# Half of a weight's low part on GpSimd, and the first loads on two queues

## The diff under test

The low part of the first two of four blocks of w1's first chunk is computed by GpSimd, between the rotation of the first key tile and the reciprocal roots of the second layer norm, with a semaphore of its own. VectorE computes the other two blocks in one instruction ahead of the token tiles' low parts. The loads of the first half of the context and of the table of small constants are issued by ScalarE; SyncE starts with the query and key weights.

```diff
@@ -271,7 +271,7 @@
         qk_hi, e_max, e_rec, att_done, xt_hi, at_hi, x2_hi, av_zero = (sem(n) for n in (
             "qk_hi", "e_max", "e_rec", "att_done", "xt_hi", "at_hi", "x2_hi", "av_zero"))
         z_done, z_exp, z_den, router_done, x_res, x_b2 = (sem(n) for n in ("z_done", "z_exp", "z_den", "router_done", "x_res", "x_b2"))
-        w1_his, w1_los, w2_his, w2_los, wout_lo = (sem(n) for n in ("w1_his", "w1_los", "w2_his", "w2_los", "wout_lo"))
+        w1_his, w1_first, w1_los, w2_his, w2_los, wout_lo = (sem(n) for n in ("w1_his", "w1_first", "w1_los", "w2_his", "w2_los", "wout_lo"))
         g_lo, f2_chunk = (sem(n) for n in ("g_lo", "f2_chunk"))
         k_sin, k_cos, k_rope, kst_hi, kst_done = (sem(n) for n in ("k_sin", "k_cos", "k_rope", "kst_hi", "kst_done"))
         y_hi, q_sin, q_cos, q_first, q_rope, qst_hi, qst_done = (sem(n) for n in ("y_hi", "q_sin", "q_cos", "q_first", "q_rope", "qst_hi", "qst_done"))
@@ -330,8 +330,6 @@
 
         @block.sync
         def _(sp):
-            sp.dma_start(ct[:, 0, :], t["ctx"][:, 0, :]).then_inc(ld["ct0"], 16)
-            sp.dma_start(small[:], t["small"]).then_inc(ld["small"], 16)
             sp.dma_start(wqk[:], t["wqk"]).then_inc(ld["wqk"], 16)
             for k in range(1, KC):
                 sp.dma_start(ct[:, k, :], t["ctx"][:, k, :]).then_inc(ld["ct%d" % k], 16)
@@ -463,6 +461,8 @@
                 c = p // 2
                 pe.wait_ge(w1_his, c + 1)
                 pe.wait_ge(w1_los, c + 1)
+                if c == 0:
+                    pe.wait_ge(w1_first, 1)
                 s = c % SLOTS
                 dst = wait_bank(pe, "F1", p)
                 for j in range(2):
@@ -660,6 +660,8 @@
         @block.scalar
         def _(act):
 
+            act.dma_start(ct[:, 0, :], t["ctx"][:, 0, :]).then_inc(ld["ct0"], 16)
+            act.dma_start(small[:], t["small"]).then_inc(ld["small"], 16)
             act.wait_ge(warm_set, 1)
             act.activation(warm[:, 1:2], warm[:, 0:1], ACT.Sin)
             for k in range(KC):
@@ -930,11 +932,10 @@
                 dve.wait_ge(at_hi, k + 1)
                 dve.tensor_tensor(attl[:, k, :], bank[PLAN["AT", k][0]], f32(atth[:, k, :]), ALU.subtract).then_inc(emptied("AT", k), 1)
 
-            def w1_rest(c, blocks=slice(0, KF), done=True):
+            def w1_rest(c, blocks=slice(0, KF)):
                 dve.wait_ge(w1_his, c + 1)
-                last = dve.tensor_tensor(w1l[c % SLOTS][:, blocks], w1r[c % SLOTS][:, blocks], f32(w1h[c % SLOTS][:, blocks]), ALU.subtract)
-                if done:
-                    last.then_inc(w1_los, 1)
+                dve.tensor_tensor(w1l[c % SLOTS][:, blocks], w1r[c % SLOTS][:, blocks], f32(w1h[c % SLOTS][:, blocks]),
+                                  ALU.subtract).then_inc(w1_los, 1)
 
             def w2_rest(c):
                 dve.wait_ge(w2_his, c + 1)
@@ -951,9 +952,8 @@
             wait_read(dve, "XM", 1)
             ln_moments(1, 1)
             ln_apply(1, 1)
-            w1_rest(0, slice(0, KF // 2), False)
+            w1_rest(0, slice(KF // 2, KF))
             rest_tokens("X2T", 0, x2l, x2h, x2_hi)
-            w1_rest(0, slice(KF // 2, KF))
             rest_tokens("X2T", 1, x2l, x2h, x2_hi)
 
             dve.wait_ge(ld["rw"], 16)
@@ -1179,6 +1179,9 @@
 
             pool.wait_ge(tables, 2)
             rotate_keys(0)
+            first = slice(0, KF // 2)
+            pool.wait_ge(w1_his, 1)
+            pool.tensor_tensor(w1l[0][:, first], w1r[0][:, first], f32(w1h[0][:, first]), ALU.subtract).then_inc(w1_first, 1)
             for i in range(T):
                 inverse_root(1, i)
```

## The program it belongs to

```python
x = x + attention0(layernorm(x), ctx)        # energy = (ctx Wq + bq)(ctx Wk + bk)^T, softmax over 512; x_m = layernorm(x) att^T
x = x + ffn0(layernorm(x))                   # gelu(s w1 + b1) w2 + b2, times sigmoid(router score), all 512 tokens kept
x = x + attention1(layernorm(x), ctx, pos)   # 32 heads of 16, axial rotary embedding of queries and keys
x = x + layernorm(x) @ ternary(W).T + bias   # weights rounded to -1, 0, 1 times their mean size
# x (4, 512, 512), ctx (4, 512, 256), w1 (512, 2048), w2 (2048, 512), all float32
```

## Where the time went without the edit

| what | us |
|---|---|
| median of 3 runs | 188.95 (188.72 to 197.72) |
| the profiled execution's own time | 190.89 |
| its span on the slowest core (core 5) | 189.0 |
| spans of the other cores | 184.7 to 188.5 |
| TensorE matmul busy | 171.0 (90%) |
| VectorE busy | 133.1 (70%) |
| ScalarE busy | 127.0 (67%) |
| GpSimd busy | 90.4 (48%) |
| granted TensorE clock of the slowest core, mean | 0.981 |

### One profiled run, no edit

The page is one execution under the profiler, slowest core; times in us unless marked ns, Lnnn a source line. Parts: engine busy times, 40 slices in busy tenths (PEclk is TensorE's granted clock), DMA queues, the critical chain, the costliest instruction groups (busy, mean ns, idle before and its releaser), DMA issues.

```text
span 189.0 us, 3881 instructions; the slowest of 8 cores (184.7 to 189.0 us)
## 1 busy us (share of the span) xinstructions
PE 171.0 (90%) x1394; PEld 139.4 (74%) x1394; DVE 133.1 (70%) x235; ACT 127.0 (67%) x265; POOL 90.4 (48%) x165
## 2 busy tenths in 40 slices
PE   7878499959999998999988798999999999899784
PEld 6456288849998996998865576788888878677563
DVE  1849884899289559894416987798989887763262
ACT  4262684426594999996633779888889887878210
POOL 4059181599999312323106888557585800112030
PEclk9999969996999999999999999999999999999999
DMA  6899800692246510510062000000000000000002
GB/s 112 170 362 362 281 10 0 189 380 97 49 179 222 175 52 0 177 45 3 0 222 88 23 2 4 1 6 1 1 5 4 4 4 1 6 2 3 0 22 89
DMA packets 4210, 15.85 MB, mean 84 GB/s; under 512 B 480, under 2 KB 1248, under 8 KB 2784
## 3 DMA queue, kind: packets, MB, share of 16 engines
q1 hardware_dynamic: 4192, 15.62, 25.2%
HBM read 15.02 MB, written 0.52 MB: 82 GB/s over the span
## 4 chain that ended last, share of the span: by engine, by line
PE 55%; POOL 14%; ACT 14%; DVE 7%; DMA 5%; issue 3%; SPq 1%; ACTq 0%; POOLq 0%; DVEq 0%
PE banks L381 20%; PE banks L582 9%; PE banks L615 9%; PE banks L604 8%; DMA wkv<-in_wkv 5%; POOL kr L1116 4%; POOL rbuf L1108 4%; POOL kr L1113 3%; ACT w2h L694 3%; DVE xn L899 2%; PE banks L491 2%; POOL x L1187 2%; ACT wt L824 1%; ACT kst L741 1%; PE banks L588 1%
## 5 line engine op out<-in xcount | busy, mean ns | idle before, releaser
L1025 DVE TENSOR_REDUCE nmx<-banks 128x1 f32<-128x512 f32 x64 | 42.1, 686 | 9.2 <-PE banks L582 8.2
L824 ACT ACTIVATE wt<-banks 128x512 f32<-128x512 f32 x64 | 35.8, 589 | 3.8 <-PE banks L604 2.4
L582 PE MATMUL banks<-kst,qst 128*128 128x512 f32 x64 | 28.1, 449 | 1.2 <-ACT qst L800 0.9
L604 PE MATMUL banks<-qst,kst 128*128 128x256 f32 x128 | 27.9, 306 | 0.6 <-ACT wt L824 0.5
L604 PEld LDWEIGHTS banks<-qst,kst 128*128 128x128 f32 x128 | 20.3, 189 | 5.5 <-ACT wt L824 2.9
L381 PE MATMUL banks<-x2h,w1h 128*128 128x256 f32 x64 | 19.1, 298 | 1.9 <-DVE x2l L905 1.9
L381 PE MATMUL banks<-x2l,w1h 128*128 128x256 f32 x64 | 18.8, 294 | 0.0
L381 PE MATMUL banks<-x2h,w1l 128*128 128x256 f32 x64 | 18.8, 293 | 0.0
L615 PE MATMUL banks<-wt,va 128*17 128x128 f32 x512 | 17.1, 274 | 0.4 <-ACT wt L824 0.4
L1122 POOL TENSOR_TENSOR kstg<-kr,kstg 128x256 fp32r<-128x256 f32 x8 | 7.9, 987 | 19.1 <-ACT kstg L750 19.1
L582 PEld LDWEIGHTS banks<-kst,qst 128*128 128x128 f32 x64 | 11.9, 187 | 5.9 <-issue 2.8
(11 more groups left out here) (179 smaller groups left out, 431.3 us busy)
## 6 DMA issues: line engine op xcount, KB each, us to landing
w1r<-in_w SPq DMA_DIRECT2D x4, 1024.0 KB, 12.7
w2r<-in_w SPq DMA_DIRECT2D x4, 1024.0 KB, 8.1
wkv<-in_wkv SPq DMA_DIRECT2D x2, 512.0 KB, 9.7
w1r<-in_l_wq SPq DMA_DIRECT2D x1, 1024.0 KB, 4.8
w2r<-in_l_wout SPq DMA_DIRECT2D x1, 1024.0 KB, 4.7
w2r<-in_l_wt SPq DMA_DIRECT2D x1, 1024.0 KB, 4.8
ct<-in_ctx SPq DMA_DIRECT2D x2, 256.0 KB, 4.4
x<-in_x SPq DMA_DIRECT2D x1, 512.0 KB, 9.6
```

Of the source, the lines that this page charges most:

```text
L582: pe.matmul(wait_bank(pe, "M", (u, n)), qst[:, u % RING, n // 2, n % 2, :], kst[:, 2 * q + n // 2, :], start=True, stop=True).then_inc(fil ...
L604: mm = pe.matmul(bank[number % SCORE_BANKS][:, pr * 2 * P:(pr + 1) * 2 * P], kst[:, 2 * q + pr, cols(n)], qst[:, u % RING, pr].rearrange(" ...
L824: act.activation(wt[:, number % WT_RING, :], bank[number % SCORE_BANKS], ACT.Exp, scale=float(HD) ** -0.5).then_inc(exp_done, 1)
L1025: dve.tensor_reduce(nmx[:, u, n:n + 1], group(dve, "M", (u, n)), AX.X, ALU.max, negate=True).then_inc(emptied("M", (u, n)), 1)
```

## A guess before measuring

After 61 us ScalarE was taken to set the pace, waiting for GpSimd's rotations. Rotations 0.8 us plus start 0.4 us gave 1.2 us off, so 187.7 us, range 186.2 to 189.3.

## Timing with the edit

New time over old: 1.028, so slower.

The change made the kernel slower: 1.028 times the time before, with a 95% interval of 1.021 to 1.036. Two executions after took 194.7 and 195.4 us; four of five of the kernel before took 188.7 to 191.9. The plain median after is 204.62 us, since in three of five executions one die ran at a granted clock of about 0.83; the ratio leaves those out.

The account below looks back on a forecast made before the run.

Parts of the forecast that it names:

- The start: Kernel start: the key weights' load, landing at 11.6 us, goes out 0.9 us earlier; counted as 0.4 us gained.
- The strongest way to the other side: VectorE's subtraction from 30.07 us stretches 2.5 times, delaying the reciprocal root 1 us; late small table cancels start's gain: 190.0 us.
- GpSimd's half of w1: GpSimd's new step takes 2.6 us, ending near 31.3, before the root at 31.97; TensorE starts w1 some 1.3 us sooner.
- the last wait: After 61 us ScalarE sets the pace and waits for GpSimd's key rotations, so TensorE's earlier w1 start isn't decisive.
- The gain from the rotations: GpSimd's key rotations, 37 to 61 us, gain about 0.8 us from less company from VectorE.

## Review

### Why the prediction was wrong

It forecast 187.7 us, 1.2 us less than before, and a change within 2% with a chance of 0.90; the kernel became 2.8% slower. Point by point:

- **The start: forecast 0.4 us gained, measured 5.5 us lost at the first energy product, in the median of the cores. This is the step that failed.** The sum looked at one load, the key weights, issued 0.9 us sooner, and put the other loads at nothing. The key weights did come sooner: GpSimd's rounding of them began at 9.6 us in the median instead of 10.2. But the table of small constants came later. It was issued at 1.16 us as before (1.17), now by ScalarE, and took 6.0 us to land on the slowest core where it had taken 3.1. Beside it ran 512 KB that had been issued after it, at 1.63 and 2.10 us: the query and key weights now went out at 0.72 us, ahead of it, and the second context half at 1.18, with it. In use the table was at 7.0 us instead of 4.2 in the median of the cores. VectorE computes angles from it for 2.3 us, and these stand in its queue ahead of the split of the query and key weights and of the context, for which TensorE waits.
- **The main cause of the outcome is that the late table pushed VectorE's chain into GpSimd's work.** VectorE's chain from the table to the low parts of the context used to end at 9.4 us, before GpSimd's subtraction of the key weights. Now it ran on while GpSimd worked. On five of eight cores an operation of this chain ended only when GpSimd's subtraction was through: 2.84 us instead of 0.68, or 3.70 for three steps instead of 0.84. On two more, one of them was held by 0.85 us beside GpSimd's rounding, and the cast of the identity behind the chain took 2.4 us instead of 1.08. With GpSimd's split held back until VectorE's chain was done, and all else as changed, no operation was stretched and the ratio fell from 1.028 to 1.0105: 1.8 of the 2.8 per cent went with the collision. With the table loaded first by SyncE, and all else as changed, it fell to 0.9973.
- **TensorE's clock added to it.** TensorE waited 2.3, 0.9 and 2.0 us in the first attention's products on the slowest core; the mean granted clock of the stretch from 8 to 24 us was 0.79 there, where no core had been below 0.90 before. Products behind the last wait were 0.43 us apart at the lower level, 1.2 GHz, instead of 0.23 at 2.4 GHz, which lost about 1.8 us on that core by this estimate. The two cores that held a clock of 1.00 were the fastest, but they had also lost the least to the waits, so no run separates the two.
- **The strongest way to the other side named the late table, but priced it as no more than the lost 0.4 us.** The trace of before showed how small the margin was: the chain behind the table is serial, and it ended on four cores only 1 us before GpSimd's subtraction began (on core 0 at 9.7 us against 10.74) and on the others 2.9 to 3.5 us before. The prediction itself reckoned a GpSimd operation beside VectorE at 2.5 times its length, only at another place, 30 us into the kernel, and there it did not come: GpSimd's half took 2.41 us and the root was not held.
- **GpSimd's half of w1: right in mechanism.** It was put at 2.6 us, ending 0.7 us ahead of the second layer norm's reciprocal root, which stands behind it in GpSimd's queue; it took 2.41 and did not hold the root back, but on the slowest core with nothing to spare, ending 0.05 us after the root's input was ready. TensorE started with w1 1.6 us sooner against the work before it (forecast 1.3). In the 5 us from its first product with w1 the granted clock was 1.00 on all cores with this half alone, where it had been 0.66 on seven of eight before. As forecast, that is not the last wait: ScalarE's wait for the key rotations grew instead, on one core from 2.52 to 5.48 us.
- **The gain from the rotations: forecast 0.8 us, measured 0.2.** With the half alone the rotations ended 30.8 us after the attention's addition, before 31.05, and the kernel took 1.0007 of the time before. VectorE's later work moved forward with TensorE's start: on core 0 it began its next low part of w2 20.7 us after the addition instead of 23.8. One pair of rotation steps beside it took 5.58 us. That this is why the rotations gained so little was not tested by itself.

The Trainium skill, "SBUF — State Buffer", section "Who interferes with whom", says that a VectorE instruction with two SBUF inputs and a GpSimd instruction that reads SBUF exclude each other, and that the later one is blocked fully. The trace agrees for the operations on which the loss rests: they (context less its high part, turns with angles) have two such inputs, and 2.84 us is what was left of GpSimd's subtraction plus about half a microsecond. Two operations with one SBUF input were held as well: the cast of the identity took 2.41 us on core 2, where it takes 0.22 with GpSimd idle, and the clamping of the angles 1.00 us instead of 0.21 on core 0. On issuing from two engines, the Trainium skill, "DMA: Bandwidth & Descriptors", section "Issuing engines are not separate DMA queues", says that such transfers run on the same engines and interleave, and that only issue time is saved. The landing times agree: the key weights were issued 0.9 us sooner, and the table, in flight beside them, took 2.9 us longer on the slowest core.

What stays open: whether the second queue or the order of issue made the table late, since both changed at once. The table as ScalarE's first load, or behind the first context half on SyncE with the weights ahead of both, was not tried. Nor do the runs say how much of the last 1 per cent with GpSimd held back is the table's lateness and how much is the hold itself.

### What to carry to other kernels

When loads move to another queue, list what each of them releases and how long a chain of small operations stands behind it. Try the load at the head of the longest serial chain first, however small it is; here the earlier large load was worth nothing, since it woke an engine whose operations held that chain up. And where GpSimd and VectorE both work from SBUF, look at the order in which their operations meet, not only at how long each takes: here one load that came 2.7 us later and another that came 0.6 us sooner, in the median, made them meet, and a subtraction of 0.68 us took 2.84.

### What the runs showed that was not expected

- A load of 80 KB, issued at the same moment and behind the same context load, took 3.1 us to land when all loads came from SyncE in order, and 6.0 us from ScalarE beside SyncE's larger ones, which now went out ahead of it or with it (on the slowest cores; up to 7.9 us, on core 7 with GpSimd held back).
- The hold between GpSimd and VectorE comes in one piece: on every core of the change some steps of VectorE were stretched (on core 6 only the cast of the identity), by 0.8 to 0.9 us beside GpSimd's rounding and by 2.2 to 2.9 us beside its subtraction, and the other subtractions of the low parts kept their 0.68 us.
- A small difference in a landing went with whether they met: core 6 had the table in use 0.25 us sooner than core 2 and GpSimd started 0.17 us later, and its first energy product came at 14.19 us, that of core 2 at 15.86. The same program spread over 8.5 us between its cores (185.1 to 193.6), where it had spread over 4.3 before.
